# K and V projected together, and Q, as float32r products of high and low parts, in a transformer layer on eight cores

## The chip, the cores and the metric

The kernel runs on all 8 NeuronCores of one Trainium2 chip, one launch per execution. Each core has its own TensorE (matrix products), VectorE, ScalarE, GpSimd and the queues that start transfers; the profile calls them PE (PEld for the loading of the stationary operand), DVE, ACT, POOL and SP. The cores work without talking to each other, and the metric is the time of the slowest core in microseconds, less being better. Times before are the median of three runs.

## What is computed

One transformer layer on x of shape (2, 512, 512): a normalisation, grouped attention with 32 query heads and 8 key heads of 16 dimensions, rotary positions (rope), a causal softmax, an output projection, a second normalisation with residual, and a feed-forward part whose results are cut to integers.

```python
def _L0_attn_ref(hidden_states, Wq, Wk, Wv, Wo):
    q = (hidden_states @ Wq.T).reshape(bsz, q_len, NH, HD).transpose(0, 2, 1, 3)
    k = (hidden_states @ Wk.T).reshape(bsz, q_len, NKV, HD).transpose(0, 2, 1, 3)
    v = (hidden_states @ Wv.T).reshape(bsz, q_len, NKV, HD).transpose(0, 2, 1, 3)
    q = _apply_rope(q, cos, sin)
    k = _apply_rope(k, cos, sin)
    scores = jnp.einsum('bkgqd,bkvd->bkgqv', qg, k) * (1.0 / np.sqrt(HD))
    scores = jnp.where(causal[None, None, None], scores, jnp.finfo(jnp.float32).min)
    probs = jax.nn.softmax(scores.astype(jnp.float32), axis=-1).astype(dt)
    out = jnp.einsum('bkgqv,bkvd->bkgqd', probs, v)
    ...
    return out @ Wo.T
...
x = x + _layernorm(_L0_attn_ref(_layernorm(x, axis=-1), Wq, Wk, Wv, Wo), axis=-1)
x = x + _layernorm(_L0_ffn_ref(_layernorm(x, axis=-1), w_gate, w_up, w_down), axis=-1)
```

Because the feed-forward part truncates, small errors ahead of it can move a result by a whole step; the kernel therefore keeps float32 accuracy throughout, either with float32 products or with sums of float32r products of high and low parts.

## The kernel before

Four cores share one batch entry. Each core computes K and V for all 512 rows of its entry, and Q, attention and the feed-forward part for 128 of them, every fourth row. The host orders the rows so that in each of the four blocks of 128 rows the core's own are every fourth (the stride SHARE).

The order of each engine's work is written out by hand; engines meet only through semaphores. The stages that matter here, by engine:

- SP (line 287 on) starts the loads in the order x(0), the identity, x(1), wk, the rope tables, wq, wv, then the gate and up weights; ScalarE's queue starts x(2) and x(3). At line 302 SP waits until Q and V are projected and K and Q stacked and then loads the down weights (wd) over the space of x, its transpose and the projection weights.
- VectorE normalises each block (L510, L499, L503, L506), with a square root on ScalarE between (L354).
- TensorE fills its waits with products of zeros (keep_warm, L765: 11 ahead of the first transposes, 13 ahead of the second). For each block it makes four transposes (L717), ScalarE copies them to xT (L358), and `k_projection` multiplies with wk (L722) in float32. A float32 product shows as two records in the trace, a float32r product as one. Then come the two halves of Q, whose stationary operand is `xT[:, k, 0:S:SHARE]`, each 4 products of 256 columns, with the transposes of stacked K (L749) for the first two blocks between them and for the last two behind. The four V blocks are spread out: two around the first Q transposes, two inside the maxima.
- VectorE applies rope to K twice and to Q twice (L535 to L538). ScalarE copies the result as float32r into the stacks k3 and q3 (`high_stacked`, L370); the low part goes into the stack by GpSimd for K (L339) and by VectorE for Q (L545). TensorE transposes the stacks (L749, L717), and ScalarE and VectorE copy the result to kT (L384, L551) and qT (L391).
- The list ATTENTION orders TensorE's attention. "M" units (L813, L815) compute scores for row maxima, which VectorE reads (L587 to L591) with three PSUM banks in turn; six units make one pair of heads. "P" are V blocks, "Q" transposes of Q, "T" transposes of the maxima (L866), "S" the scores for the exponential, "V" the products with V.
- GpSimd clears pads at the start, clears two strips of kT once all four blocks are normalised (L334), makes the low part of the stacked K (L339), and later the low parts of the first half of the gate and up weights (L346), in pieces of 256 columns.

Of the kernel before, what the change touches and what calls it, by code (L numbers as in the profile page):

```python
# [25 lines left out]
P = 128  # L26
# [38 lines left out]
K_BANK, Q_BANK, V_BANK = (4, 5), (6, 7), 0  # L65
KT_BANK = ((1, 2), (3, 4))
QT_BANK = (5, 6, 7, 5)
# [17 lines left out]
ATTENTION = [("M", 0), ("M", 1), ("M", 2), ("P", 2), ("M", 3), ("Q", 2), ("M", 4), ("P", 3), ("M", 5), ("Q", 3), ("M", 6), ("M", 7),  # L85
# [25 lines left out]
def layer_kernel(nc, x_in, own_in, tables, wk_in, wq_in, wv_in, wo_in, gu_in, wd_in, out):  # L111
    with ExitStack() as ctx:
# [10 lines left out]
        def sem(name):  # L123
            return ctx.enter_context(nc.semaphore(name))
# [4 lines left out]
        xT, e = place("xT", [P, KD, S], F32, e)  # L129
        wk, e = place("wk", [P, KD, KV // 2], F32, e)  # L130
        wv, e = place("wv", [P, KD, KV // 2], F32, e)
        wq, e = place("wq", [P, KD, D], F32, e)
# [8 lines left out]
        wdh, _ = place("wdh", [P, NBLK, D], F32R)  # L141
# [62 lines left out]
        wk_loaded, wq_loaded, wv_loaded = sem("wk_loaded"), sem("wq_loaded"), sem("wv_loaded")  # L204
# [10 lines left out]
        xt_copied = [sem(f"xt_copied{t}") for t in range(TB)]  # L215
        k_psum, q_psum, v_psum, v_copied = sem("k_psum"), sem("q_psum"), sem("v_psum"), sem("v_copied")
# [69 lines left out]
        def _(sp):  # L286
# [16 lines left out]
            sp.wait_ge(v_psum, 1)  # L303
# [9 lines left out]
        def _(pool):  # L313
            pool.memset(warm[:, :], 0.0).then_inc(warm_ready, 1)  # L314
            pool.memset(epsc[:, :], EPS).then_inc(eps_ready, 1)
            pool.memset(kT[0:SLOT, :, 1, :].bitcast(F32), 0.0).then_inc(kt_zeroed, 1)

# [10 lines left out]
            pool.wait_ge(xn_ready, TB)  # L328
            pool.wait_ge(kt_zeroed, 1)
            pool.wait_ge(masks_ready, 2)  # L330
            for n, (rows, value) in enumerate(((slice(MROW, MROW + MROWS), 1.0), (slice(MROW, MROW + 2), 0.0))):

                pool.wait_ge(pads_ready, 6 + n)
                pool.memset(kT[rows, :, 1, :].bitcast(F32), value).then_inc(pads_ready, 1)  # L334
            pool.wait_ge(pads_ready, 8)
# [15 lines left out]
        def _(act):  # L351
# [4 lines left out]
            def copy_xT(t):  # L356
                act.wait_ge(xt_psum, t + 1)
                act.activation(xT[:, :, t * P:(t + 1) * P], blocks(t), ACT.Copy).then_inc(xt_copied[t], 1)  # L358
# [20 lines left out]
            def copy_kT(phase):  # L379
                act.wait_ge(kt_psum, phase + 1)  # L380
                act.wait_ge(kt_zeroed, 1)
                act.wait_ge(pads_ready, 8)
# [16 lines left out]
            for t in range(TB - 1):  # L399
                root(t)  # L400
            copy_xT(0)
# [15 lines left out]
            act.wait_ge(v_psum, 1)  # L417
            act.activation(vone[:, :, :, 0:HD], bank(V_BANK).rearrange("p (t g d) -> p t g d", t=TB, d=HD),
                           ACT.Copy).then_inc(v_copied, 1)
# [62 lines left out]
        def _(dve):  # L482
# [32 lines left out]

            def rope(u):
# [7 lines left out]
                else:  # L524
                    shape, o = [P, 2, NKV, HD], 2 * i
                    src = ps[:, K_BANK[i], 0:2 * P]
                    cos, sin = [tab[:, a + 2 * i * HD:a + 2 * (i + 1) * HD].rearrange("p (t d) -> p t d", d=HD).unsqueeze(2)
                                for a in (T_COSK, T_SINK)]
                    dve.wait_ge(k_psum, i + 1)
                src = src.rearrange("p (t h d) -> p t h d", t=2, d=HD)  # L530
# [16 lines left out]
            def copy_kT(phase):  # L547
                dve.wait_ge(kt_psum, phase + 1)
                dve.wait_ge(pads_ready, 8)
# [20 lines left out]
            normed(3, i3)  # L570
            rope(0)
# [140 lines left out]
        def _(pe):  # L712
# [7 lines left out]
            def project(signal, where, lhs, w, cols):  # L720
                for k in range(KD):
                    ins = pe.matmul(where, lhs(k), w[:, k, cols], start=(k == 0), stop=(k == KD - 1))  # L722
                if signal:
                    ins.then_inc(signal, 1)

            def block_of(t):
                return lambda k: xT[:, k, t * P:(t + 1) * P]

            def k_projection(t):
                pe.wait_ge(xt_copied[t], 1)  # L730
                o = t % 2 * P
                project(k_psum if t % 2 else None, ps[:, K_BANK[t // 2], o:o + P], block_of(t), wk, slice(0, KV // 2))

            def v_projection(t):
                if t == 0:
                    pe.wait_ge(wv_loaded, 16)

                    pe.wait_ge(xt_copied[0], 1)
                project(v_psum if t == TB - 1 else None, ps[:, V_BANK, t * P:(t + 1) * P], block_of(t), wv, slice(0, KV // 2))

            def k_transposes(phase):
                pe.wait_ge(k_stacked, phase + 1)

                for t in range(1, TB):
                    pe.wait_ge(xt_copied[t], 1)
# [7 lines left out]
            def q_stacked_transposes(j):  # L753

                pe.wait_ge(q_stacked, j // 2 + 1)
                if j == 3:

                    pe.wait_ge(qt_copied, 1)
# [26 lines left out]
            for i in range(2):  # L785
                if i == 1:
                    pe.wait_ge(pads_ready, 6)
                    k_transposes(0)
# [218 lines left out]
```

## Time and profile before

| | before |
|---|---|
| median of 3 runs | 99.27 us (98.64 to 100.22) |
| profiled execution | 99.39 us |
| its span on the slowest core (core 3) | 97.3 us, the other cores 94.1 to 96.9 |
| PE busy | 83.3 us, 86% of the span |
| PEld busy | 62.4 us, 64% |
| DVE busy | 69.0 us, 71% |
| ACT busy | 48.9 us, 50% |
| POOL busy | 29.4 us, 30% |
| share of PE in the chain that ended last | 69% |

The span runs from the first to the last instruction of one core; the time of an execution is longer by what lies around it. Busy times of PE are modelled from the sizes of products, which overlap, so starts are a better guide than ends: the distance of two starts is what a product costs in a row of products. A share of busy time is an average over stages, so what a change in one stage is worth is read from that stage's own rows and from the chain of waits.

### The profile page before, as it was taken

The page shows a single profiled execution, that of the slowest core. Times are in us where ns is not written, and L with a number is a line of the kernel's source. Part 1 is how long each engine was busy: PE and PEld are TensorE (multiplying, and loading weights), DVE is VectorE, ACT ScalarE, POOL GpSimd, SP SyncE. Part 2 cuts the span into 40 slices and gives each one's busy share as a digit, 9 for nine tenths or more (in the row PEclk, how much of TensorE's full clock was granted, in tenths as well). Part 3 has the DMA queues.
Part 4 walks back from the last instruction along what each step waited for, and adds up shares of the span by engine and source line. Part 5 has one row for each costly group of instructions (what it writes and reads, how often), then busy time and mean ns, then how long its engine had stood idle before and what let it go on. Part 6 is the DMA issues. An engine that isn't in the chain of part 4 may idle for free.

```text
span 97.3 us, 1489 instructions; the slowest of 8 cores (94.1 to 97.3 us)
## 1 busy us (share of the span) xinstructions
PE 83.3 (86%) x536; PEld 62.4 (64%) x536; DVE 69.0 (71%) x172; ACT 48.9 (50%) x86; POOL 29.4 (30%) x43
## 2 busy tenths in 40 slices
PE   4935999999899999999997968998999999998100
PEld 1304379999888768675375424863999998985000
DVE  4238913579975897878999977979998457170791
ACT  3201424356787859997769856952722222171010
POOL 7901086356006467969297000000000000000000
PEclk9997599999999999999999999999999999999975
DMA  1989999999999999840000000000000000000003
GB/s 13 234 254 330 278 333 308 330 343 327 340 347 339 366 303 315 287 177 0 0 0 0 7 0 0 0 0 0 0 0 0 7 0 0 0 0 0 0 0 111
DMA packets 2599, 13.02 MB, mean 134 GB/s; under 512 B 288, under 2 KB 800, under 8 KB 1696
## 3 DMA queue, kind: packets, MB, share of 16 engines
q1 hardware_dynamic: 2160, 12.27, 39.2%
q10 hardware_dynamic: 432, 0.66, 2.4%
q8 instruction: 4, 0.07, 0.2%
q14 instruction: 3, 0.02, 0.1%
HBM read 12.66 MB, written 0.26 MB: 133 GB/s over the span
## 4 chain that ended last, share of the span: by engine, by line
PE 69%; DVE 13%; ACT 6%; DMA 6%; issue 3%; DVEq 0%; ACTq 0%
PE ps L910 16%; PE ps L722 9%; PE ps L717 7%; PE ps L813 6%; PE ps L834 6%; DMA x<-x 6%; PE ps L927 6%; PE ps L848 5%; PE ps L765 4%; PE ps L890 4%; PE ps L815 2%; PE ps L866 2%; ACT probs L436 2%; PE ps L837 2%; DVE kT L551 1%
## 5 line engine op out<-in xcount | busy, mean ns | idle before, releaser
L346 POOL TENSOR_TENSOR gul<-gu_raw,guh 128x256 fp32r<-128x256 f32 x24 | 19.6, 845 | 12.2 <-ACT guh L377 12.2
L765 PE MATMUL ps<-warm 128*128 128x512 bf16 x39 | 12.5, 480 | 1.3 <-POOL warm L314 1.3
L436 ACT ACTIVATE probs<-ps 128x384 f32<-128x384 f32 (+1 forms) x24 | 11.8, 531 | 3.4 <-PE ps L837 3.2
L834 PE MATMUL ps<-qT,kT 128*128 128x256 f32 (+2 forms) x32 | 11.7, 410 | 0.0
L813 PE MATMUL ps<-kT,qT 128*128 128x256 f32 (+2 forms) x32 | 11.4, 406 | 0.0
L587 DVE TENSOR_REDUCE mx<-ps 128x1 f32<-128x512 f32 (+1 forms) x16 | 9.5, 619 | 2.3 <-PE ps L815 2.1
L765 PEld LDWEIGHTS ps<-warm 128*128 128x128 bf16 x39 | 4.6, 121 | 7.4 <-issue 4.3
L354 ACT ACTIVATE sd<-mv,epsc 128x1 f32<-128x1 f32 x7 | 2.1, 294 | 13.1 <-DVE mv L499 13.1
L834 PEld LDWEIGHTS ps<-qT,kT 128*128 128x128 f32 x32 | 6.3, 196 | 2.8 <-ACT probs L436 1.5
L613 DVE TENSOR_TENSOR wdl<-wd_raw,wdh 128x1536 fp32r<-128x1536 f32 (+1 forms) x4 | 7.3, 1831 | 0.1
L815 PE MATMUL ps<-maskb,identb 128*128 128x128 bf16 x32 | 7.4, 230 | 0.0
L837 PE MATMUL ps<-identb,maskb 128*128 128x128 bf16 x32 | 7.4, 230 | 0.0
L683 DVE SCALAR_TENSOR_TENSOR f_y<-ps,rstd,f_y 128x192 f32<-128x192 f32 (+2 forms) x8 | 2.8, 391 | 6.1 <-PE ps L910 6.1
L377 ACT ACTIVATE guh<-gu_raw 128x768 fp32r<-128x768 f32 x8 | 6.7, 842 | 0.0
L813 PEld LDWEIGHTS ps<-kT,qT 128*128 128x128 f32 x32 | 6.4, 199 | 0.0
L910 PE MATMUL ps<-gul,x2h 128*128 128x384 f32 (+2 forms) x32 | 6.3, 319 | 0.0
L848 PE MATMUL ps<-probs,vone 128*32 128x512 f32 (+3 forms) x64 | 5.6, 442 | 0.6 <-ACT probs L436 0.6
L470 ACT ACTIVATE f_y<-ps,gate_scale 128x384 f32<-128x384 f32 (+2 forms) x4 | 2.2, 548 | 7.3 <-PE ps L910 7.3
L629 DVE TENSOR_TENSOR gul<-gu_raw,guh_late 128x704 fp32r<-128x704 f32 (+1 forms) x8 | 5.8, 783 | 0.0
L535 DVE TENSOR_TENSOR rope_sum<-ps,tab 128x256 f32<-128x256 f32 x4 | 1.7, 424 | 5.5 <-PE ps L722 5.4
L377 ACT ACTIVATE guh_late<-gu_raw 128x704 fp32r<-128x704 f32 (+1 forms) x8 | 5.3, 708 | 0.0
L910 PEld LDWEIGHTS ps<-gul,x2h 128*128 128x128 f32 x32 | 5.3, 189 | 0.0
(107 smaller groups left out, 181.2 us busy)
## 6 DMA issues: line engine op xcount, KB each, us to landing
gu_raw<-gu SPq DMA_DIRECT2D x2, 1536.0 KB, 16.1
wd_raw<-wd SPq DMA_DIRECT2D x1, 2816.0 KB, 12.3
gu_raw<-gu SPq DMA_DIRECT2D x1, 1408.0 KB, 24.5
wq<-wq SPq DMA_DIRECT2D x1, 1024.0 KB, 9.9
wo_raw<-wo SPq DMA_DIRECT2D x1, 1024.0 KB, 21.2
gu_raw<-gu SPq DMA_DIRECT2D x1, 1024.0 KB, 26.8
x<-x SPq DMA_DIRECT2D x2, 256.0 KB, 6.1
x<-x ACTq DMA_DIRECT2D x2, 256.0 KB, 6.0
```

The costliest lines, as they stand in the source:

```text
L346: ins = pool.tensor_tensor(lo[:, cols], raw[:, cols], hi[:, cols], ALU.subtract)
L377: act.activation(hi, raw, ACT.Copy).then_inc(w_hi[name], 1)
L436: act.activation(probs[half][:, 2 * pair + e, o:end], ps[:, S_BANK[n % len(S_BANK)], 0:end - o], ACT.Exp, scale=float(SCALE)).then_inc(exp ...
L587: dve.tensor_reduce(m[:, qb, e:e + 1], src[:, 0:(qb + 1) * P], AX.X, ALU.max, negate=True).then_inc(max_read, 1)
L722: ins = pe.matmul(where, lhs(k), w[:, k, cols], start=(k == 0), stop=(k == KD - 1))
L765: pe.matmul(bank(WARM_BANK), warm[:, 0:P], warm[:, :], start=True, stop=True)
L813: pe.matmul(ps[:, k, o:o + n], qT[:, j, qb * P:(qb + 1) * P], kT[:, j, e, 0:n], start=True, stop=False, skip_group_check=True)
L815: ins = pe.matmul(ps[:, k, o + qb * P:o + (qb + 1) * P], identb[:, :], maskb[:, :], start=False, stop=True, skip_group_check=True)
L834: pe.matmul(ps[:, k, o:o + S - first], kT[:, j, e, kb * P:(kb + 1) * P], qT[:, j, first:S], start=True, stop=False, skip_group_check=True)
L837: ins = pe.matmul(ps[:, k, o:o + P], maskb[:, :], identb[:, :], start=False, stop=True, skip_group_check=True)
L848: ins = pe.matmul(ps[2 * HD * i:2 * HD * (i + 1), PV_BANK, kb * P:S], vone[:, kb, g, :], probs_of(half, kb)[:, i, :], start=(kb == 0), sto ...
L910: ins = pe.matmul(ps[:, GU_BANK[c % 2][which], 0:CHUNKS[c]], a[:, k, :], gu_at(w, c, k, which), start=(n == 0 and k == 0), stop=(n == 2 an ...
```

## The change

K and V get one weight array wkv of 512 x 256 and one product per block of rows. Every projection becomes a sum of three float32r products: high part of x with high part of the weights, low part of x with high, high part of x with low. The high part is ScalarE's copy to float32r. The low part of transposed x is made by VectorE (transposes in PSUM minus high part), the low parts of the weights by GpSimd (raw minus high part). The four transposes of x stand together ahead of all projections; the V blocks leave the attention list; V is copied in two parts. GpSimd clears the strips of kT at once instead of after the normalisation. PSUM banks are dealt anew, and the first transposes of stacked Q wait for the first copy of V.

```diff
-K_BANK, Q_BANK, V_BANK = (4, 5), (6, 7), 0
-KT_BANK = ((1, 2), (3, 4))
-QT_BANK = (5, 6, 7, 5)
+KV_BANK, Q_BANK = (4, 5), (6, 7)
+KT_BANK = ((1, 2), (3, 0))
+QT_BANK = (4, 6, 7, 4)
...
-ATTENTION = [("M", 0), ("M", 1), ("M", 2), ("P", 2), ("M", 3), ("Q", 2), ("M", 4), ("P", 3), ("M", 5), ("Q", 3), ("M", 6), ("M", 7),
+ATTENTION = [("M", 0), ("M", 1), ("M", 2), ("M", 3), ("Q", 2), ("M", 4), ("M", 5), ("Q", 3), ("M", 6), ("M", 7),
              ("T", 0)] + [("M", PU + u) for u in range(2, LEAD)]
...
-            sp.dma_start(wk[:, :, :], wk_in).then_inc(wk_loaded, 16)
+            sp.dma_start(wkv[:, :, :], wkv_in).then_inc(wkv_loaded, 16)
             sp.dma_start(tab[:, 0:T_EYE], tables[:, 0:T_EYE]).then_inc(tab_loaded, 16)
             sp.dma_start(wq[:, :, :], wq_in).then_inc(wq_loaded, 16)
-            sp.dma_start(wv[:, :, :], wv_in).then_inc(wv_loaded, 16)
...
             pool.memset(kT[0:SLOT, :, 1, :].bitcast(F32), 0.0).then_inc(kt_zeroed, 1)
+            for n, (rows, value) in enumerate(((slice(MROW, MROW + MROWS), 1.0), (slice(MROW, MROW + 2), 0.0))):
+                pool.wait_ge(kt_zeroed, 1 + n)
+                pool.memset(kT[rows, :, 1, :].bitcast(F32), value).then_inc(kt_zeroed, 1)
+            pool.wait_ge(kt_zeroed, 3)
...
-            pool.wait_ge(xn_ready, TB)
...
+            def low_of(lo, raw, hi, signal):
+                for k in range(KD):
+                    ins = pool.tensor_tensor(lo[:, k, :], raw[:, k, :], hi[:, k, :], ALU.subtract)
+                ins.then_inc(signal, 1)
+
+            pool.wait_ge(wkv_hi, 1)
+            low_of(wkvl, wkv, wkvh, wkv_lo)
+            for i in range(2):
+                pool.wait_ge(wq_hi, i + 1)
+                low_of(*[w[:, :, WIDE[i]] for w in (wql, wq, wqh)], wq_lo)
             for i in range(2):
                 pool.wait_ge(hi_stacked, i + 1)
...
             copy_xT(0)
             root(TB - 1)
+            act.wait_ge(wkv_loaded, 16)
+            act.activation(wkvh[:, :, :], wkv[:, :, :], ACT.Copy).then_inc(wkv_hi, 1)
             for t in range(1, TB):
                 copy_xT(t)
+            act.wait_ge(wq_loaded, 16)
+            for cols in WIDE:
+                act.activation(wqh[:, :, cols], wq[:, :, cols], ACT.Copy).then_inc(wq_hi, 1)
             high_stacked(0)
+            copy_v(0)
             high_stacked(1)
+            copy_v(1)
...
+            def low_xT(t):
+                dve.wait_ge(xt_hi[t], 1)
+                dve.tensor_tensor(xTl[:, :, t * P:(t + 1) * P], blocks(t), xTh[:, :, t * P:(t + 1) * P],
+                                  ALU.subtract).then_inc(xt_lo[t], 1)
...
+            def kv_projection(t):
+                where = ps[:, KV_BANK[t // 2], t % 2 * KV:(t % 2 + 1) * KV]
+                pe.wait_ge(xt_hi[t], 1)
                 if t == 0:
+                    pe.wait_ge(wkv_hi, 1)
+                for n, (a, w) in enumerate(((xTh, wkvh), (xTl, wkvh), (xTh, wkvl))):
+                    if n == 1:
+                        pe.wait_ge(xt_lo[t], 1)
+                    if n == 2 and t == 0:
+                        pe.wait_ge(wkv_lo, 1)
+                    for k in range(KD):
+                        ins = pe.matmul(where, a[:, k, t * P:(t + 1) * P], w[:, k, :], start=(n == 0 and k == 0),
+                                        stop=(n == 2 and k == KD - 1))
+                if t % 2:
+                    ins.then_inc(kv_psum, 1)
+
+            def q_projection(i):
+                pe.wait_ge(wq_hi, i + 1)
+                for n, (a, w) in enumerate(((xTh, wqh), (xTl, wqh), (xTh, wql))):
+                    if n == 2:
+                        pe.wait_ge(wq_lo, i + 1)
+                    for k in range(KD):
+                        ins = pe.matmul(ps[:, Q_BANK[i], 0:D // 2], a[:, k, 0:S:SHARE], w[:, k, WIDE[i]],
+                                        start=(n == 0 and k == 0), stop=(n == 2 and k == KD - 1))
+                ins.then_inc(q_psum, 1)
...
             transpose_x(0)
             transpose_x(1)
-            pe.wait_ge(wk_loaded, 16)
-            k_projection(0)
             transpose_x(2)
-            k_projection(1)
             transpose_x(3)
-            k_projection(2)
-            k_projection(3)
-            pe.wait_ge(wq_loaded, 16)
...
+            for t in range(TB):
+                kv_projection(t)
+            q_projection(0)
+            pe.wait_ge(pads_ready, 6)
+            k_transposes(0)
+            q_projection(1)
             k_transposes(1)
-            v_projection(0)
             q_stacked_transposes(0)
-            v_projection(1)
             q_stacked_transposes(1)
```

## Rows read from the trace of the kernel before

**Rows 1.** Cores: span, and mean granted clock of TensorE.
```profile
core 3: 97.3 us, clock 0.965
...
core 6: 94.1 us, clock 0.985
```

**Rows 2.** Chain of waits of core 3 in time: start us, us, what.
```profile
13.52 0.44 PE ps L717 x4
...
23.62 0.42 DVE rope_sum L535
...
28.41 0.95 PE ps L722 x8
```

**Rows 3.** Timeline of PE, core 3: start us, us, engine, line, operation, out<-in, shape, count.
```profile
20.27 1.04 PE L749 MATMUL ps<-tab,k 128*128 128x128 f32 x8
21.14 2.13 PE L722 MATMUL ps<-wq,xT 128*128 128x256 f32 x8
23.11 1.04 PE L749 MATMUL ps<-tab,k 128*128 128x128 f32 x8
```

**Rows 4.** Timeline from 18.6, 62.0 and 83.0 us: loads of the stationary operand.
```profile
18.40 1.73 PEld L722 LDWEIGHTS ps<-wq,xT 128*128 128x128 f32 x7
...
61.97 2.35 PEld L890 LDWEIGHTS ps<-wo_raw,oT 128*128 128x128 f32 x11
...
82.81 0.55 PEld L910 LDWEIGHTS ps<-gul,x2h 128*128 128x128 f32 x4
```

**Rows 5.** Groups of PEld by line and form: busy us, mean ns of one.
```profile
L910 PEld LDWEIGHTS ps<-gul,x2h 128*128 128x128 f32 x32 | 5.3, 189 | 0.0
...
L722 PEld LDWEIGHTS ps<-wq,xT 128*128 128x128 f32 x16 | 3.9, 327 | 0.0
...
L890 PEld LDWEIGHTS ps<-wo_raw,oT 128*128 128x128 f32 x16 | 3.0, 190 | 1.2 <-issue 0.8
```

**Rows 6.** ScalarE on core 3: two rows of its timeline, one of its groups.
```profile
11.40 0.29 ACT L354 ACTIVATE sd<-mv,epsc 128x1 f32<-128x1 f32 x1 [0.47 <-DVE mv L499]
...
13.99 0.60 ACT L358 ACTIVATE xT<-ps 128x512 f32<-128x512 f32 x1 [2.30 <-PE ps L717]
...
L377 ACT ACTIVATE guh<-gu_raw 128x768 fp32r<-128x768 f32 x8 | 6.7, 842 | 0.0
```

**Rows 7.** GpSimd on core 3: three rows of its timeline, and its group of the page.
```profile
12.53 3.65 POOL L334 MEMSET kT<- 4x2048 f32 x2 [4.86 <-DVE x L506]
...
21.25 2.28 POOL L346 TENSOR_TENSOR gul<-gu_raw,guh 128x256 fp32r<-128x256 f32 x3
30.15 2.11 POOL L346 TENSOR_TENSOR gul<-gu_raw,guh 128x256 fp32r<-128x256 f32 x3 [6.61 <-ACT guh L377]
...
L346 POOL TENSOR_TENSOR gul<-gu_raw,guh 128x256 fp32r<-128x256 f32 x24 | 19.6, 845 | 12.2 <-ACT guh L377 12.2
```

**Rows 8.** Timeline of VectorE, core 3: a normalising, and first reductions of three head pairs.
```profile
7.71 0.55 DVE L506 TENSOR_SCALAR x<-x,mv,rstd 128x512 f32<-128x512 f32 x1
...
27.66 1.16 DVE L587 TENSOR_REDUCE mx<-ps 128x1 f32<-128x512 f32 x2 [0.64 <-PE ps L815]
...
32.73 1.15 DVE L587 TENSOR_REDUCE mx<-ps 128x1 f32<-128x512 f32 x2
...
36.49 1.15 DVE L587 TENSOR_REDUCE mx<-ps 128x1 f32<-128x512 f32 x2
```

**Rows 9.** wk's issue in the timeline; its page row: KB, us from issue to landing.
```profile
2.10 0.43 SPq L290 DMA_DIRECT2D wk<-wk  x1
...
wk<-wk SPq DMA_DIRECT2D x1, 256.0 KB, 6.9
```

**Rows 10.** Core 3: timeline row of PE, then windows (last columns: granted clock, DMA share, GB/s).
```profile
8.40 0.94 PE L717 MATMUL ps<-tab,x 128*128 128x128 f32 x4 [2.64 <-DVE x L506]
...
8.00:9.00 1.00, 0.60 (x4) 0.63 (x5) 0.85 (x2) 0.00 (x0) 0.00 (x0) 0.79 0.96 293
...
11.00:12.00 1.00, 1.00 (x4) 0.30 (x2) 0.96 (x6) 0.29 (x1) 0.00 (x0) 0.51 0.87 248
```

More of the change, by code:

```diff
@@ L108, with layer_kernel @@
 SCALAR += [("O", 1)]
-def layer_kernel(nc, x_in, own_in, tables, wk_in, wq_in, wv_in, wo_in, gu_in, wd_in, out):
+def layer_kernel(nc, x_in, own_in, tables, wkv_in, wq_in, wo_in, gu_in, wd_in, out):
     with ExitStack() as ctx:
@@ L128, in layer_kernel @@
         x, e = place("x", [P, TB, D], F32, a_first)
[L129 to L132, printed above, removed]
+        xTh, e = place("xTh", [P, KD, S], F32R, e)
+        a_kv, a_q = e, e + 4 * KD * KV
+        wkv, e = place("wkv", [P, KD, KV], F32, a_kv)
+        wkvl, e = place("wkvl", [P, KD, KV], F32R, a_kv)
+        wq, e = place("wq", [P, KD, D], F32, a_q)
+        wql, e = place("wql", [P, KD, D], F32R, a_q)
         rope_sum, e = place("rope_sum", [P, TB + KD, P], F32, e)
@@ L140, in layer_kernel @@
         at[0] = max(e_first, e)
-        wdh, _ = place("wdh", [P, NBLK, D], F32R)
+        a_early = at[0]
+        wdh, e_wdh = place("wdh", [P, NBLK, D], F32R)
+        xTl, e = place("xTl", [P, KD, S], F32R, a_early)
+        wqh, e = place("wqh", [P, KD, D], F32R, e)
+        wkvh, e = place("wkvh", [P, KD, KV], F32R, e)
+        assert e <= e_wdh
         gu_raw, _ = place("gu_raw", [P, 2 * KD * F], F32)
@@ L214, in layer_kernel @@
         xn_ready, xt_psum = sem("xn_ready"), sem("xt_psum")
-        xt_copied = [sem(f"xt_copied{t}") for t in range(TB)]
-        k_psum, q_psum, v_psum, v_copied = sem("k_psum"), sem("q_psum"), sem("v_psum"), sem("v_copied")
+        xt_hi, xt_lo = [[sem(f"xt_{w}{t}") for t in range(TB)] for w in ("hi", "lo")]
+        wkv_hi, wkv_lo, wq_hi, wq_lo = sem("wkv_hi"), sem("wkv_lo"), sem("wq_hi"), sem("wq_lo")
+        kv_psum, q_psum, v_copied = sem("kv_psum"), sem("q_psum"), sem("v_copied")
         rope_done, hi_stacked = sem("rope_done"), sem("hi_stacked")
@@ L357, in copy_xT @@
                 act.wait_ge(xt_psum, t + 1)
-                act.activation(xT[:, :, t * P:(t + 1) * P], blocks(t), ACT.Copy).then_inc(xt_copied[t], 1)
+                act.activation(xTh[:, :, t * P:(t + 1) * P], blocks(t), ACT.Copy).then_inc(xt_hi[t], 1)
             def high_stacked(u):
@@ L570, in _ @@
             normed(3, i3)
+            for t in range(TB):
+                low_xT(t)
             rope(0)
@@ L744, in k_transposes @@
                 for t in range(1, TB):
-                    pe.wait_ge(xt_copied[t], 1)
+                    pe.wait_ge(xt_lo[t], 1)
+                if phase == 1:
+                    pe.wait_ge(xt_lo[0], 1)
                 for b, t in ((b, t) for b in range(2) for t in (2 * phase, 2 * phase + 1)):
@@ L776, in _ @@
             transpose_x(1)
[L777 to L778 removed]
             transpose_x(2)
[L780 removed]
             transpose_x(3)
[L782 to L790 removed]
+            for t in range(TB):
+                kv_projection(t)
[3 more added lines that the diff above has]
+            q_projection(1)
             k_transposes(1)
[L792 removed]
             q_stacked_transposes(0)
[L794 removed]
             q_stacked_transposes(1)
@@ L843, in times_v @@
                 if kb == 0:
-                    pe.wait_ge(*((pv_copied, 1) if half else (v_copied, 1)))
+                    pe.wait_ge(*((pv_copied, 1) if half else (v_copied, 2)))
                 for i in range(HALF):
@@ L982 @@
     wq = np.asarray(L0_attn_Wq).T.reshape(D, NPAIR, 2, G, HD).transpose(0, 1, 3, 2, 4).reshape(D, D)
-    wk, wv = [np.asarray(w).T for w in (L0_attn_Wk, L0_attn_Wv)]
+    wkv = np.concatenate([np.asarray(w).T for w in (L0_attn_Wk, L0_attn_Wv)], axis=1)
     wo = np.asarray(L0_attn_Wo).T.reshape(NKV, G, HD, D).transpose(0, 2, 1, 3).reshape(P, G, D)
@@ L991 @@
         wd[:n, i] = wdT[o:o + n]
-    shared = {"wk": by_k(wk), "wq": by_k(wq), "wv": by_k(wv), "wo": wo, "gu": np.concatenate(gu, axis=1), "wd": wd}
+    shared = {"wkv": by_k(wkv), "wq": by_k(wq), "wo": wo, "gu": np.concatenate(gu, axis=1), "wd": wd}
     in_maps = []
```

49 lines of the change are left out of this document (14 added, 35 removed).

## The prediction

> **What bounds the kernel now.** I read the cores first, then the chain of waits in order of time, then each engine's timeline between 7 and 37 us, then the single instructions that the change touches. The time is that of the slowest core, core 3, whose span is 97.3 us [rows 1]; the run around it took 99.39, so 2.1 us lie outside the span. The sum below is made against this 99.39, which is 0.12 above the median of 99.27. In the chain the reader should see that from 13.52 us on TensorE sets the pace: the transposes of x, the K blocks, Q, then the K transposes, with VectorE's rope between them [rows 2, 3]. The last rope (its first line at 23.62) leads over the stacking and the transposes of Q to the first maxima, which VectorE reads from 27.66 [rows 2, 8]. Two V blocks lie behind that point on the chain, one of them at 28.41 for 0.95 us [rows 2]. They hold up the maxima: the first pair of heads needs 32.73 - 27.66 = 5.07 us on VectorE, the second, without V between, 36.49 - 32.73 = 3.76 [rows 8]. So V's last two blocks are worth 1.31 us, and no more.
>
> **The change on TensorE.** The transposes of x now come in one go. With x(1) at 13.52 and 0.44 each [rows 2], x(3) is through at 14.84; VectorE's normalising is done by then in either kernel. Then come 4 blocks of K and V with 12 products each, float32r, 256 columns, weights read without a gap. The same shape runs in the last gate and up products: four loads start within 0.55 us, the last lasting 0.189, so one product every (0.55 - 0.189)/3 = 0.12 us [rows 4, 5]. That is 48 x 0.12 = 5.76 us, to 20.60.
>
> Q is the place where I chose. Its stationary operand is every fourth column of transposed x. Before, the eight records of a Q half were (1.73 - 0.327)/6 = 0.234 us apart, and those of the output projection, which move as many columns from a stationary operand without gaps, (2.35 - 0.190)/10 = 0.216 [rows 4, 5]. The moving work is the same, so in Q it is the load that paces, and its 0.327 us against 0.190 says so too [rows 5]. The load of a float32r operand lasts what that of a float32 one does (0.189 and 0.190, [rows 5]), so I take the strided one at 0.234 per product as before. But where float32 had 8 records a half, there are now 12: 12 x 0.234 = 2.81 us a half, against 1.97 before (21.14 to 23.11, [rows 3]). The bounds are 0.12 and 0.234 per product, 1.44 and 2.81 us a half; I take the upper one, because the row it comes from is this very access.
>
> The Trainium skill (TensorE: Matmul & The Clock Gate, LDWEIGHTS) lets a load's time depend on the number of columns alone, about 107 ns for 128. By it Q would cost 1.44 a half and the sum would be rival A's; the row of Q's loads does not agree.
>
> First half of Q: 20.60 to 23.41. K transposes, phase 0: 21.14 to 23.11 shows Q's second half behind them, and they took 21.14 - 20.27 = 0.87 [rows 3]. Now: 23.45 to 24.32 if GpSimd has delivered (below). Second half of Q: 24.32 to 27.13. Before it ended at 23.11. Its rope began 0.51 later, at 23.62, because VectorE was still copying K; that copy is now over long before, and I allow 0.2, to 27.33. The rope is 27.33 - 23.62 = 3.71 us late, and all behind it as far as the first maximum likewise, to 31.37.
>
> **The new work on the other engines, and what hides it.** ScalarE: the high parts of wkv and of the two halves of wq are three copies of 128x1024; from 0.842 for 128x768 [rows 6] I take 1.07 each, at most 1.12. wkv's copy stands behind the last square root (11.40 + 0.29) and ends at 12.8, before x(1) is transposed: hidden. Behind it are the three copies of transposed x (from 13.99, 0.60 and less, [rows 6]), to 15.7, and then wq's, to 16.8 and 17.8; TensorE wants them at 20.60 and later. Without this cover each would cost 1.1. The V copies, now two of half size behind the two K stackings, replace one; the first Q transposes wait for the first of them, which is done by 21, long before Q's stacking.
>
> VectorE: four low parts of x from PSUM, 128x512, at most twice the 0.42 of a 128x256 operation [rows 2]. They run in the time in which it waited for K; the last is over by 16.8, wanted at about 19.6.
>
> GpSimd: pieces of 128x256, 0.70 us each with VectorE quiet (2.11 for 3) and 0.76 beside it (2.28 for 3, [rows 7]). wkv's four: 12.9 to 15.7 or 15.9; the first block wants them at 14.84 + 0.96 = 15.80, so nothing or 0.1. wq's eight begin at 16.9 and the low part of the first K stacking, of the same size, is queued behind all of them, though its input is ready by about 20 (two blocks at 17.7, rope, ScalarE's copy): nine pieces end at 23.2 to 23.7. The K transposes wait for this, and TensorE gets there at 23.41. So here two engines arrive together, and I add 0.04. Were GpSimd quicker, nothing would be won.
>
> Memsets: the two of 3.65 us together [rows 7] move ahead of the others, so GpSimd clears until about 9 us. The first normalising (7.71, [rows 8]) may have to wait for one that is running; the transposes and the counted warm-up products behind it would move with it. Bounds: nothing, and 0.5 us, one of the small memsets. I take 0.2.
>
> Transfers: wkv is one transfer of twice wk's size, and wv's place is gone. wk was issued at 2.10 and landed 6.9 us later, at 9.0 [rows 9]. The queues moved 293 and 248 GB/s in two stretches of that time [rows 10], so the 256 KB more are about 1 us: wkv at 10.0, wanted at 11.7, and wq, 1.1 MB with the tables behind it, some 4 us after that, at 14.1, wanted at 15.7. Hidden. The load of wd waits for Q's stacking alone and comes out of the queue about as before, with a use only after the maxima.
>
> **The sum.** Maxima 3.71 late, less 1.31 for the V blocks that no longer interrupt them: 2.40; plus 0.2 for the memsets: 2.6. Behind the maxima nothing is changed and TensorE stays on the chain. 99.39 + 2.6 = **102.0 us**. The shorter cores (94.1, [rows 1]) would have to lose 5.8 to overtake core 3.
>
> **Rivals.** *A, not slower: Q's loads do not pace.* For it: three float32r passes are fewer columns than four of float32, 0.12 against 0.234. Against it: the spacing and the length of the old loads [rows 4, 5]. TensorE then waits for GpSimd until 23.45 all the same, so only the second half gains, 12 x 0.114 = 1.37: 100.6. It decides at 101.26 (2% over the median), where a product of Q takes 0.17.
>
> *B, the clock.* On core 3 TensorE stood still for 2.64 us before 8.40, and the granted clock then was 0.5 from about 8.6 to 12.0 [rows 10], that is 1.2 GHz. In the new order V's products no longer lie among the transposes of K and Q. Between Q's end (27.1) and the first maxima (30.8) stand only transposes, with gaps of about 1.0 and 0.8. If these gaps count singly, they are too short beside 2.64 and the clock stays. If the transposes do not help, the gap is 3.7 us and it falls while the maxima run: 3.4 us at half speed lose 1.7 us of TensorE's work. VectorE sets the pace of the maxima, so between nothing and half of it stays hidden, 0.85 to 1.7; I take 1.1 as an estimate: 102.0 + 1.1 = 103.1.
>
> The Trainium skill (TensorE: Matmul & The Clock Gate, Part 4: PE-mode transpose) says that transposes do not count as activity for the clock in the way products do. By that rule B comes true. No row of this profile has such a stretch, so it stays a rival.
>
> *C, GpSimd becomes the bound.* Over the whole run one of its pieces takes 0.845 [rows 7], in company with VectorE. Nine at that price end at 24.5, 1 us behind TensorE: 103.0. Against it: rope has only two sums of SBUF operands in this time.
>
> **How the numbers follow.** Forecast 0.55 (its own range 101.4 to 102.6, from the bounds of the memsets, the GpSimd pieces and the rope's start); A 0.18; B 0.13; C 0.09; the remaining 0.05 for something that I have not seen, of which 0.03 faster. The range that holds 8 in 10 runs from A's lower end to B: 100.4 to 103.4. About 2% either way, 97.3 to 101.3, is what a measurement of this kernel can tell from no change. Faster 0.03; within 2%: A and the lowest of the forecast, 0.22; slower 0.75.
>
> **What would show it.** In the new profile: the K and V products 0.12 us apart and through near 20.6 on a core like core 3; Q's loads at 0.33 us and its products 0.23 apart (A: 0.12); the K transposes beginning where Q's first half ends, with GpSimd's K low part ending within 0.3 of it (C: a wait of 1 us there); first maxima near 31.4 and the first pair of heads done in 3.8 instead of 5.1; a granted clock of 1.00 from 20 to 40 us (B: 0.5 near 29 to 33). I am wrong if Q takes under 2 us a half, or if the start of the maxima moves by less than 3 us.

## The result, and the profile after

The changed kernel takes 103.92 us (median of 4 runs, 103.86 to 104.23) where the kernel before, beside it on the same chip, takes 99.44: a ratio of 1.0485, 95% interval 1.0416 to 1.0554. The sign was forecast, the size was not: 102.0 us, with a range to 103.4. Ratios here and below leave out the few executions in which the cores of a die ran at a lower clock and took some per cent longer; the times given are medians of all. The profiled execution took 103.97 us with a span of 101.7 on core 6, 4.4 us more than core 3 had before [rows 1].

First the cores:

```profile
core 1: 99.1 us, clock 0.988
...
core 3: 101.5 us, clock 0.940
...
core 6: 101.7 us, clock 0.940
```

Even the shortest core lost 5.0 us against the shortest of before (94.1, [rows 1]), and the slowest ones have a lower mean clock than any core had. Then the chain of waits of core 6 in order of time (start us, us, what), which answers to [rows 2]:

```profile
7.57 1.33 DVE x L529
...
10.12 4.95 PE ps L809 x13
15.07 1.31 PE ps L750 x12
16.38 5.75 PE ps L765 x48
22.13 2.80 PE ps L777 x12
...
25.98 2.83 PE ps L777 x12
...
28.83 0.42 DVE rope_sum L566
...
32.88 1.16 DVE mx L620 x2
```

Between the transposes of x(1) and the first maximum this is the forecast: 48 products of K and V in 5.75 us, two halves of Q in 2.80 and 2.83, the last rope at 28.83. But the transposes begin at 15.07 where they began at 13.52 [rows 2], and ahead of them stand a normalising of 1.33 us (0.55 in [rows 8]) and 13 warm-ups of 4.95. VectorE's and GpSimd's timelines of core 6 show why the first of these is so long, and what happens at the other end of the stretch; the single row between them is VectorE's on core 3 before:

```profile
7.57 1.32 DVE L529 TENSOR_SCALAR x<-x,mv,rstd 128x512 f32<-128x512 f32 x1
...
36.43 0.64 DVE L633 TENSOR_TENSOR ms<-mx,ms 128x8 f32<-128x8 f32 x1
37.00 1.14 DVE L620 TENSOR_REDUCE mx<-ps 128x1 f32<-128x512 f32 x2
```

```profile
32.64 0.17 DVE L600 TENSOR_TENSOR ms<-mx,ms 128x8 f32<-128x8 f32 x1
```

```profile
3.09 3.65 POOL L326 MEMSET kT<- 4x2048 f32 x2
6.80 0.16 POOL L329 MEMSET k<- 128x64 f32 x1
...
8.22 0.39 POOL L334 MEMSET ms<- 128x144 f32 x2
...
13.49 2.78 POOL L343 TENSOR_TENSOR wkvl<-wkv,wkvh 128x256 fp32r<-128x256 f32 x4 [4.22 <-ACT wkvh L423]
...
18.14 5.98 POOL L343 TENSOR_TENSOR wql<-wq,wqh 128x256 fp32r<-128x256 f32 x8 [1.87 <-ACT wqh L428]
24.08 1.43 POOL L354 TENSOR_TENSOR k<-rope_sum,k 128x256 fp32r<-128x256 f32 x2
...
34.94 2.11 POOL L361 TENSOR_TENSOR gul<-gu_raw,guh 128x256 fp32r<-128x256 f32 x3 [7.17 <-ACT guh L392]
```

The two strips now end at 6.74 (3.09 + 3.65), and the pads follow back to back until 8.61 (8.22 + 0.39). Before, the last pad was over at 4.78, and GpSimd idle when x(0) came:

```profile
4.41 0.37 POOL L323 MEMSET ms<- 128x144 f32 x2
```

The normalising, issued at 7.57, ends at 8.89. On cores 0, 3 and 4 it is issued at 7.08, 7.40 and 6.77 and ends at the same 8.88 to 8.89; on the four cores where x(0) came sooner it is issued at 5.53 to 5.91 and ends at 7.02, with the strips. So a late one does not wait for one memset, but until GpSimd's queue has its next gap, a wait for a semaphore. TensorE's timeline after, then one row of core 3 before, then the granted clock after (the column behind POOL's) by windows:

```profile
9.04 1.09 PE L750 MATMUL ps<-tab,x 128*128 128x128 f32 x4 [3.82 <-DVE x L529]
9.92 5.16 PE L809 MATMUL ps<-warm 128*128 128x512 bf16 x13
```

```profile
9.13 4.39 PE L765 MATMUL ps<-warm 128*128 128x512 bf16 x13
```

```profile
7.00:9.00 2.00, 0.00 (x0) 0.00 (x0) 1.48 (x2) 0.29 (x1) 2.00 (x7) 0.63 0.99 300
9.00:11.00 2.00, 1.96 (x7) 1.30 (x8) 1.79 (x6) 0.37 (x2) 0.27 (x2) 0.50 1.06 342
11.00:14.00 3.00, 3.00 (x8) 1.06 (x7) 2.81 (x8) 1.94 (x4) 0.51 (x1) 0.50 1.02 314
...
28.00:33.00 5.00, 3.49 (x25) 2.77 (x24) 3.43 (x9) 2.94 (x7) 0.00 (x0) 1.00 0.97 329
```

TensorE stood idle for 3.82 us instead of 2.64 [rows 10]. The granted clock was 0.5 (1.2 GHz) until 14.3 us, where before it was back at 12.0. Between 28 and 33, where rival B saw it fall, it was 1.00, on the other cores too.

### The profile page after: what moved, and what is told of

Its sections match the earlier page's. It is cut to its first block, busy times and chain, and to the rows that moved or that the text cites. A ratio compares the mean times of both kernels' runs of the same rounds, so it can differ in the third digit from the quotient of the medians.

```text
span 101.7 us, 1488 instructions; the slowest of 8 cores (99.1 to 101.7 us)
## 1 busy us (share of the span) xinstructions
PE 84.5 (83%) x528; PEld 63.0 (62%) x528; DVE 72.3 (71%) x176; ACT 51.3 (50%) x90; POOL 38.3 (38%) x55
## 4 chain that ended last, share of the span: by engine, by line
PE 67%; DVE 14%; ACT 7%; DMA 5%; issue 2%; DVEq 0%; ACTq 0%
PE ps L944 15%; PE ps L765 6%; PE ps L777 6%; PE ps L870 6%; PE ps L961 5%; PE ps L750 5%; DMA x<-x 5%; PE ps L884 5%; PE ps L849 5%; PE ps L809 5%; PE ps L924 4%; DVE mx L620 2%; PE ps L900 2%; ACT probs L459 2%; PE ps L873 2%
## 5 line engine op out<-in xcount | busy, mean ns | idle before, releaser
L343 POOL TENSOR_TENSOR wql<-wq,wqh 128x256 fp32r<-128x256 f32 x8 | 6.0, 784 | 1.9 <-ACT wqh L428 1.9
L750 PE MATMUL ps<-tab,x 128*128 128x128 f32 x16 | 2.6, 311 | 3.8 <-DVE x L529 3.8
```

The source lines that it names most:

```text
L750: ins = pe.transpose(ps[0:n, k, i * P:(i + 1) * P], a, identf)
```

## Experiments: is it the start?

My theory after this reading (T): what is missing in the forecast is the start, through the moved strips. Its rival (R): the projections alone cost 4.4 us, and the late start is a late x. The kernel before was run beside each kernel on the same chip; ratios are to that.

**The strips left out.** The lines of the strip memsets go, and the waits for them count to 1.

```diff
-            for n, (rows, value) in enumerate(((slice(MROW, MROW + MROWS), 1.0), (slice(MROW, MROW + 2), 0.0))):
-                pool.wait_ge(kt_zeroed, 1 + n)
-                pool.memset(kT[rows, :, 1, :].bitcast(F32), value).then_inc(kt_zeroed, 1)
-            pool.wait_ge(kt_zeroed, 3)
```

> The changed kernel without the two strip memsets on GpSimd that the change moved to the front (the rows of kT that carry the subtracted maxima keep the zeros of the first memset, so the maxima are not taken off the scores). Theory T, the start: the extra loss is the first normalise waiting behind GpSimd's queue of memsets, which the moved strips lengthen. Then the queue is through about 3.5 us sooner, the first normalise takes 0.55 us again instead of 1.3 to 2.1, TensorE's first transpose moves from 9.04 to 8.2 or earlier on the late cores, and the time falls by 0.8 to 1.9 us, to 102.0 to 103.1. Rival R, the projections alone cost 4.4 us and the late start is only a late x: time stays at 103.7 to 104.2.

Measured: 102.97 us, ratio 1.027 (1.020 to 1.034). VectorE and TensorE of its core 3, where x(0) came nearly as late as on core 6 above:

```profile
7.41 0.55 DVE L524 TENSOR_SCALAR x<-x,mv,rstd 128x512 f32<-128x512 f32 x1
```

```profile
8.11 1.09 PE L745 MATMUL ps<-tab,x 128*128 128x128 f32 x4 [2.95 <-DVE x L524]
8.99 3.87 PE L804 MATMUL ps<-warm 128*128 128x512 bf16 x13
12.69 1.47 PE L745 MATMUL ps<-tab,x 128*128 128x128 f32 x12
```

The normalising is back at 0.55, the transposes of x(1) begin at 12.69, and the time is 0.95 less than 103.92, as T had it. It is still 1.2 above the forecast without its 0.2 for the memsets, 101.8. The ratio of 1.027 comes closer to 101.8 / 99.39 = 1.024 only because the kernel before took longer on this chip (99.38 to 100.75). A part of what is left shows on the longest core, 1:

```profile
16.44 0.74 PE L760 MATMUL ps<-wkvl,xTh 128*128 128x256 f32 x4 [0.98 <-POOL wkvl L338]
```

TensorE waits 0.98 us for the low part of wkv, for which the forecast had nothing or 0.1.

**The strips moved, alone.** The kernel before with nothing but these memsets moved to the front.

```diff
             pool.memset(kT[0:SLOT, :, 1, :].bitcast(F32), 0.0).then_inc(kt_zeroed, 1)
+            for n, (rows, value) in enumerate(((slice(MROW, MROW + MROWS), 1.0), (slice(MROW, MROW + 2), 0.0))):
+                pool.wait_ge(kt_zeroed, 1 + n)
+                pool.memset(kT[rows, :, 1, :].bitcast(F32), value).then_inc(kt_zeroed, 1)
+            pool.wait_ge(kt_zeroed, 3)
...
-            pool.wait_ge(xn_ready, TB)
```

> The kernel before, with one part of the change alone: the two strip memsets moved from behind the normalising to the front of GpSimd's queue. Theory T: the part costs by itself; on cores where x(0) is there only behind 6.8 us the first normalise waits for the queue (1.3 to 2.1 us long instead of 0.55), T0 starts at 9.0, and a second stretch of granted clock 0.5 can follow: 0.6 to 1.4 us, 100.0 to 100.9, a ratio of 1.006 to 1.014. Rival R (VectorE waits for one memset at most, and the start has slack): 99.2 to 99.6, a ratio of 0.997 to 1.002.

Measured: 101.10 us, ratio 1.013 (1.004 to 1.022). On its core 7:

```profile
7.39 1.49 DVE L502 TENSOR_SCALAR x<-x,mv,rstd 128x512 f32<-128x512 f32 x1
```

```profile
9.03 1.09 PE L713 MATMUL ps<-tab,x 128*128 128x128 f32 x4 [2.83 <-DVE x L502]
9.90 4.89 PE L761 MATMUL ps<-warm 128*128 128x512 bf16 x13
```

Cores 0, 3, 5 and 7, whose first normalising was held up until 8.9, have spans of 98.1 to 99.9; the others 94.4 to 95.6. The move costs 1.3% with nothing else changed, and the interval excludes R's 1.002: T again, though 101.10 is 0.2 above its range of times. The granted-clock column of core 7 reads 1.00 all through, yet its 13 warm-ups take 4.89 us, where core 1 needs 2.97: the column can miss a slow stretch that the distance of the products shows.

**Is it the clock?** 22 warm-ups ahead of the first transposes instead of 11, in the changed kernel and in the one before.

```diff
-WARM_LOAD, WARM_WO, WARM_NORM = (11, 13, 0, 0), (3, 2), 10
+WARM_LOAD, WARM_WO, WARM_NORM = (22, 13, 0, 0), (3, 2), 10
```

> The changed kernel with 22 warm-up products ahead of the first transposes instead of 11, so that TensorE stands still for at most 1.5 us there instead of 3.8 on the late cores. Theory T says that the stretches at granted clock 0.5 from 7.5 to 14.3 us come from that standstill and cost about 2.4 us (13 warm-ups 5.2 us long instead of 2.8): x(1) is transposed near 12.3 instead of 14.9, the late cores become like the others (spans 99.1 to 99.6) and the time is 101.3 to 102.2, with the granted clock 1.00 from 7 to 20 us. Rival R (the clock at the start is hidden behind the loads and the wait for GpSimd's low part of wkv): 103.6 to 104.2.

> The kernel before with 22 warm-up products instead of 11, nothing else changed. Theory T: its slowest core (97.3) had a stand of 2.64 us ahead of the first transposes and a granted clock of 0.5 in 8.6 to 12.0, the others (94.1 to 95) had none; without the stand the slowest core becomes like them, and the time falls from 99.4 to 96.4 to 97.6. Rival R (that core is late by its loads, the clock costs nothing): 99.0 to 99.6.

Measured: changed 102.66 us, ratio 1.024 (1.017 to 1.031); before 98.95, ratio 0.984 (0.975 to 0.994). TensorE of core 7 of the changed one, where x(0) is still normalised late:

```profile
9.03 0.63 PE L750 MATMUL ps<-tab,x 128*128 128x128 f32 x4 [0.83 <-DVE x L529]
9.49 2.97 PE L809 MATMUL ps<-warm 128*128 128x512 bf16 x13
12.30 1.50 PE L750 MATMUL ps<-tab,x 128*128 128x128 f32 x12
...
16.20 0.74 PE L765 MATMUL ps<-wkvl,xTh 128*128 128x256 f32 x4 [1.46 <-POOL wkvl L343]
```

The first transposes stand at 9.03 as before, but the idle time is 0.83, the granted clock is 1.00 from 7 to 16 us on all eight cores of both kernels, the 13 warm-ups take 2.97, and x(1) comes at 12.30 instead of 14.91. The time fell less than theory T had it (102.66 against 101.3 to 102.2). The last row tells why: with the clock whole, TensorE is so early that it stands 1.46 us for GpSimd's low part of wkv. In the changed kernel this wait lay hidden under the slow clock on core 6; on core 1 it was there (1.44). So the two losses don't add. In the kernel before, which has no such wait, no core is left above 96.0 us in the profile: with one number changed it is 1.6% faster, the only one here that beats both kernels, if by less than 2%. Its time of 98.95 lies above T's 96.4 to 97.6 and just below the rival's 99.0 to 99.6. One reason is the price of the warm-ups: on its longest core, 0, x(0) is normalised at 6.23 (5.68 + 0.55), but the first transposes begin behind the warm-ups at 8.63.

**The pads later.** The six pad memsets behind the low part of wkv, where GpSimd had a gap; a complete kernel.

```diff
             low_of(wkvl, wkv, wkvh, wkv_lo)
+            pool.memset(k3[:, :, :, MROW:MROW + 2].bitcast(F32), 1.0).then_inc(pads_ready, 1)
...
```

> The changed kernel, complete, with the six pad memsets moved behind the low part of wkv, into a gap of GpSimd of about 1.8 us. Theory T: the queue in front of the first normalise now ends with the strips and the two mask casts, near 7.5 us, so late cores normalise in 0.55 and the time falls as without the strips, by 0.8 to 1.9 us; the pads may push the low parts of wq back by up to 0.3, so 102.0 to 103.3. Rival R (the projections alone): 103.7 to 104.2. Rival P (GpSimd is the bound behind 16 us, so that anything put there costs): slower than 104.2.

Measured: 103.46 us, ratio 1.031 (1.023 to 1.040), between the theories. The late normalisings are back at 0.55 to 0.65, but on its core 2 (rows of GpSimd, then of TensorE):

```profile
17.99 5.98 POOL L337 TENSOR_TENSOR wql<-wq,wqh 128x256 fp32r<-128x256 f32 x8
```

```profile
24.76 1.06 PE L791 MATMUL ps<-tab,k 128*128 128x128 f32 x8 [0.60 <-issue]
```

On a core whose clock is whole GpSimd has no gap: the low parts of wq start behind the pads, and TensorE waits 0.60 ahead of the K transposes. What the front of the queue won, its middle gave back.

## Experiments: the projections and the maxima

These were run on two other chips, the changed kernel once more among them.

> The changed kernel as it is, once more, on the chip of the three runs beside it, so that these can be set against it. Both theories: 103.5 to 105.0; cores on which x(0) is normalised behind GpSimd's memsets begin T0 at 9.0 and have their granted clock at 0.5 for one or two stretches behind it.

Measured: 103.76 us, ratio 1.044 (1.036 to 1.053), with spans up to 101.9 on a core with two slow stretches. The kernel before varies more (98.65 to 100.04 here); in its profile the two longest cores, 3 and 7, are the two whose granted clock was lowered at the start. Among kernels with 22 warm-ups, whose clock is whole at the start, I compare the times, also between chips, as the changed kernel took 103.92 and 103.76 on two of them.

**Q without gaps in its operands.** 22 warm-ups, and ScalarE copies the core's own columns of transposed x together.

```diff
+            act.activation(xqh[:, :, :], xTh[:, :, 0:S:SHARE], ACT.Copy).then_inc(xq_ready, 1)
+            act.activation(xql[:, :, :], xTl[:, :, 0:S:SHARE], ACT.Copy).then_inc(xq_ready, 1)
...
-                        ins = pe.matmul(ps[:, Q_BANK[i], 0:D // 2], a[:, k, 0:S:SHARE], w[:, k, WIDE[i]],
+                        ins = pe.matmul(ps[:, Q_BANK[i], 0:D // 2], a[:, k, :], w[:, k, WIDE[i]],
```

> The changed kernel with 22 warm-ups, and the stationary operands of Q copied by ScalarE into tiles without gaps (two copies of 128x512 behind the high parts of wq), so that only the access pattern of Q's weight loads is different. Theory S (the strided load paces Q, 0.234 per product against 0.12): the products are 0.12 apart, a half is 1.44 instead of 2.81; the first half then ends about when GpSimd's first K low part does, so nearly all of 2 x 1.37 is gained: 102.7 less 2.2 to 2.8, 99.9 to 100.5 (101.3 if the first half has to wait for GpSimd). Rival (something else paces Q, the moving weights or the three passes): the products stay 0.23 apart and the time is 102.3 to 103.2.

Measured: 101.61 us, ratio 1.025 (1.016 to 1.033). The groups of loads, in the changed kernel (core 6) and in this one:

```profile
L777 PEld LDWEIGHTS ps<-wqh,xTl 128*128 128x128 f32 x8 | 2.1, 329 | 0.0
```

```profile
L787 PEld LDWEIGHTS ps<-wqh,xql 128*128 128x128 f32 x8 | 1.1, 191 | 0.0
```

A load takes 191 ns instead of 329, the products come 0.12 us apart, and Q ends at 25.0 instead of 27.5 on cores that start alike. So the stride paces Q: theory S. The Trainium skill's rule that a load's time follows from its columns alone (TensorE: Matmul & The Clock Gate, LDWEIGHTS) is not borne out by this pair: 128 columns either way. Of the 2.5 us won on TensorE 1.05 come out, and 101.61 lies above the 99.9 to 100.5 of theory S. VectorE now sets the pace behind Q: on core 6 its copies of K last from 24.45 to 25.75, and only then, at 25.79, the last rope begins. And there is a new loss, seen in the granted clock of core 6, beside core 1:

```profile
27.00:29.00 2.00, 1.09 (x8) 0.86 (x8) 1.94 (x5) 1.90 (x4) 0.00 (x0) 1.00 1.00 344
29.00:31.00 2.00, 1.77 (x8) 1.24 (x9) 1.31 (x3) 1.97 (x4) 0.00 (x0) 0.66 0.97 330
```

```profile
29.00:31.00 2.00, 1.55 (x9) 1.09 (x9) 1.36 (x3) 1.98 (x3) 0.00 (x0) 1.00 0.98 322
```

On cores 2, 3, 6 and 7 the clock falls under the first maxima, and the first pair takes 4.8 us (29.88 to 34.71 on core 6) instead of 4.1. That is rival B, in a kernel whose Q is quicker.

**Products into the idle stretch.** The same kernel with 8 warm-ups more between the transposes of K and of Q.

```diff
             k_transposes(1)
+            pe.wait_ge(v_copied, 2)
+            keep_warm(8, KV_BANK[1])
             q_stacked_transposes(0)
```

> The kernel with 22 warm-ups and Q's gapless operands, and 8 warm-up products more between the K transposes of the second half and the first Q transposes, where TensorE stood idle for 1.6 us (25.85 to 27.46). In that kernel four of eight cores had the granted clock at 0.5 from about 28 to 32 us, under the first maxima, after a stretch with nothing but transposes, and the first pair then took 4.6 to 4.9 us instead of 4.1. Theory B (the stretch without products lets the clock fall): with products in it the clock stays at 1.00 on all cores, the first pair takes 4.1 us, and the time falls by 0.5 to 0.9, to 100.7 to 101.1. Rival (the fall comes from something else, the maxima themselves or the start): the clock falls all the same and the time stays within 0.3 of 101.6.

Measured: 101.56 us, ratio 1.017 (1.005 to 1.029). The clock is 1.00 on all eight cores from 20 to 35 us (core 7 below), and the first pair takes 4.11 everywhere:

```profile
29.00:31.00 2.00, 1.32 (x10) 0.80 (x8) 1.33 (x3) 1.98 (x4) 0.00 (x0) 1.00 0.94 316
```

So the fall that B named is shown, and it stays away with products in the stretch. The median did not move by the 0.5 that I expected; the slowest core of this profile had its second block of x 0.7 us later than core 6 of the run above. The worth can be read from the first maximum to the end of the span: 99.3 - 29.88 = 69.4 us on core 6 above, 98.7 - 29.98 = 68.7 on its core 1, whose clock stayed whole, and 99.3 - 30.57 = 68.7 on core 7 here. So the fall costs 0.7 us. The 8 products also fill idle time, 1.61 of the 2.3 us in which TensorE stood still in the stretch, so it stays open whether the fall needs the transposes to count for nothing or follows the idle time.

**Q in float32 again.**

```diff
-                for n, (a, w) in enumerate(((xTh, wqh), (xTl, wqh), (xTh, wql))):
+                for k in range(KD):
+                    ins = pe.matmul(ps[:, Q_BANK[i], 0:D // 2], xTh[:, k, 0:S:SHARE].bitcast(F32), wq[:, k, WIDE[i]], ...
```

> The changed kernel with 22 warm-ups, and Q made in float32 again from the high part of transposed x and wq itself, 8 products a half (the low part of x is left out of Q; ScalarE's and GpSimd's parts of wq are gone). Theory (the forecast's sum): the records are 0.234 apart as before, a half lasts 1.97 instead of 2.81, so 2 x 0.84 = 1.7 us are gained: 100.7 to 101.4. Rival P (GpSimd's eleven microseconds of low parts are what holds the K transposes and the second half): freeing GpSimd gives more, under 100.3. Rival R (Q is not on the path): 102.3 to 103.0.

Measured: 100.81 us, ratio 1.016 (1.009 to 1.022), 1.85 less than 102.66, as the forecast's sum has it. Q's first half on core 6, as in [rows 3]:

```profile
20.09 2.12 PE L768 MATMUL ps<-wq,xTh 128*128 128x256 f32 x8
```

**The third pass later.** First the two passes with the high part of wkv for all blocks, then the third. The sums of two blocks then stand open at once in one PSUM bank, so K and V are not those of the reference in this run; the products, their number and their waits are those meant.

```diff
-            for t in range(TB):
-                kv_projection(t)
+            for passes in ((0, 1), (2,)):
+                for t in range(TB):
+                    kv_projection(t, passes)
```

> The changed kernel with 22 warm-ups, and the K and V products in another order: first the two passes with the high part of wkv for all four blocks, then the four blocks of the third pass, so that TensorE needs GpSimd's low part of wkv 2.9 us later. Theory L (with the clock whole, the wait for that low part, which ends at 14.5 to 16.1, is what comes next, 1.4 to 1.7 us of TensorE on every core): the wait goes, KV ends 5.8 us behind its start, and the time falls by 1.0 to 1.6, to 101.0 to 101.7; part is given back where the first K low part, queued behind wq's eight pieces, is now later than Q's first half. Rival (GpSimd's queue sets the start of the second half whatever KV does): 102.4 to 103.0.

Measured: 101.64 us, ratio 1.025 (1.018 to 1.032): 1.0 less than 102.66, as theory L had it. K and V end at 19.5 instead of 21.0 on the late cores, Q at 26.5 instead of 27.5: a third of the gain is given back to the wait for K's low part.

**The mended losses together.** 22 warm-ups, gapless operands, the filled stretch, and the third pass of blocks 0 and 2 (one open sum in each bank) behind their other passes; the strips stay at the front.

```diff
+            for t, passes in ((0, (0, 1)), (2, (0, 1)), (0, (2,)), (2, (2,)), (1, (0, 1, 2)), (3, (0, 1, 2))):
+                kv_projection(t, passes)
```

> The changed kernel with all of its found losses taken away together: 22 warm-ups, the third pass of the K and V blocks 0 and 2 moved behind their other passes (so that GpSimd's low part of wkv is wanted 1 us later), gapless operands for Q, and 8 warm-ups between the transposes. By the theory KV ends near 20.0 on the late cores, Q's first half near 21.5, GpSimd's K low part near 22.4, the second half near 24.8, the first maxima are read near 29 instead of 32.9, and the time is 99.6 to 100.6, no better than the kernel before (99.44), since GpSimd's and ScalarE's low and high parts still delay K. Rival (the float32r form pays once its losses are gone): under 98.9.

Measured: 101.97 us, ratio 1.019 (1.008 to 1.030), above the 99.6 to 100.6 expected; spans 97.0 to 98.6, but 99.6 on a core that had x(0) only at 7.4 us. GpSimd and TensorE of core 6:

```profile
21.42 0.92 POOL L358 TENSOR_TENSOR k<-rope_sum,k 128x256 fp32r<-128x256 f32 x1
```

```profile
22.44 1.06 PE L802 MATMUL ps<-tab,k 128*128 128x128 f32 x8 [1.09 <-issue]
```

TensorE stands 1.09 us ahead of the K transposes for GpSimd's low part, which starts behind eight pieces of wq, 0.58 after its input (ScalarE's copy, until 20.84) is there. Another 0.46 us of the wait for wkv's low part is left. Here the wait of rival C is there, though not by slower pieces (5.81 us for eight): TensorE comes earlier, GpSimd is the bound, and in this order of work the form does not pay.

**GpSimd quiet during the first pair.**

```diff
+            pool.wait_ge(max_split, 1)
             for name in GU_EARLY:
```

> The changed kernel with GpSimd's low parts of the gate and up weights held back until the maxima of the first pair have been split, nothing else changed. Theory V (the part of V's 1.31 us that did not come back, 0.36, is VectorE waiting in its two-input step at the end of the pair for a running GpSimd piece): that step takes 0.17 instead of 0.64 us, the first pair 3.65 to 3.8 instead of 4.1, and the time falls by 0.3 to 0.45 unless the weights come late. Rival (the maxima are paced by TensorE's products and VectorE's reductions themselves): the pair stays at 4.0 to 4.1 and the time within 0.15.

Measured: 103.46 us, ratio 1.036 (1.027 to 1.045). VectorE and GpSimd of core 0:

```profile
36.57 0.17 DVE L634 TENSOR_TENSOR ms<-mx,ms 128x8 f32<-128x8 f32 x1
36.66 1.15 DVE L621 TENSOR_REDUCE mx<-ps 128x1 f32<-128x512 f32 x2
...
40.37 0.66 DVE L634 TENSOR_TENSOR ms<-mx,ms 128x8 f32<-128x8 f32 x1
40.95 1.15 DVE L621 TENSOR_REDUCE mx<-ps 128x1 f32<-128x512 f32 x2
```

```profile
36.82 8.32 POOL L362 TENSOR_TENSOR gul<-gu_raw,guh 128x256 fp32r<-128x256 f32 x12 [11.13 <-DVE ms L634]
```

The first pair takes 36.66 - 33.05 = 3.61 us, and the step at its end 0.17: theory V. But the second pair, now beside GpSimd, takes 4.29 where it took 3.76, with 0.66 for the same step. The two together are 7.9 in either kernel: the wait moved. From the first maximum to the end of the span it is 101.7 - 33.05 = 68.65 us here and 101.7 - 32.88 = 68.82 on core 6 of the changed kernel. So at most 0.2 of the 0.3 to 0.5 by which the median is below 103.76 and 103.92 come from this edit, and where the rest comes from is not shown.

## Why the prediction was wrong, point by point

| from [rows 2, 8] to the chain of after | forecast | measured |
|---|---|---|
| transposes of x(1) | +0.2 | 15.07 - 13.52 = +1.55 |
| from there to the first maximum | +3.71 | (32.88 - 15.07) - (27.66 - 13.52) = +3.67 |
| first pair of heads | -1.31 | (37.00 - 32.88) - 5.07 = -0.95 |
| sum | +2.6 | +4.27, of 4.4 between the spans |

- **The step that failed** is the memsets: "Bounds: nothing, and 0.5 us, one of the small memsets. I take 0.2." The mechanism was named, the normalising waiting behind a memset with the transposes and counted warm-ups behind it. Its bound was wrong twice. The wait is for the queue up to its next gap, 0.8 to 1.6 us (1.32 to 2.12 less 0.55); the first transposes begin 0.64 later (9.04 against 8.40). And the longer standstill was followed by 6.8 us at half clock on TensorE instead of 3.4, which makes the other 0.9 of the 1.55; I had listed the old stretch in [rows 10] but not joined it to this step. The strips moved alone cost 1.3%; left out, 0.95 of the 1.9 us between forecast and result come back.
- **K and V, Q, the K transposes**: 0.12 and 0.234 us a product as forecast, rope at 13.76 behind the transposes of x(1) (forecast 13.81). Taking Q's spacing from the old rows of the same access, and not from the column count, was right; rival A fell.
- **GpSimd** was in time on core 6 only because TensorE was late: wkv's low part came at 16.27 (13.49 + 2.78), not at 15.9, and was wanted at about 17.2. On the four cores with their clock whole (1, 2, 5 and 7) it held TensorE up by 1.44 to 1.46 us, and with the strips left out by 0.98 on the longest core. So "nothing or 0.1" is the second term that failed, hidden by the first: I worked the sum for one core, on which this wait does not show.
- **V's worth** was mis-sized, 0.95 for 1.31: the two-input step at the end of the pair took 0.64 beside GpSimd's pieces, where it took 0.17 before.
- **Rival B** did not happen in the changed kernel (1.00 from 14.3 us on), with 3.5 us of nothing but transposes from 28.8 to 32.3. It happened where Q was quicker and the stretch was 4.3 us (24.98 to 29.23), and cost 0.7 us there, less than my 0.85 to 1.7.

The losses are shown as far as they were taken away one by one. Why the clock fell on just four of the seven cores with like timelines stays open.

## What to carry to other kernels

Work that is moved to the front of an idle engine is not free: ask which queue it now stands back to back with, which other engine's instructions wait for that queue, and whether a counted wait (warm-ups, a clock) turns a short delay into a long one. Work the sum for the slowest and for the fastest core, since a loss on one hides a wait that the other shows. And when a faster stage empties an engine of products, look at the granted clock of the next stage.

## What the runs showed of the hardware

- VectorE's normalising, with one SBUF input, does not get in between back-to-back memsets of GpSimd: it ended 0.28 us behind the end of the strips (6.74 to 7.02) or of the pads (8.61 to 8.89), at each of which GpSimd waits for a semaphore. The Trainium skill (SBUF — State Buffer, Who interferes with whom) has the two engines share a port pair that one instruction holds for its whole length against VectorE's two-port operations. The rows agree that VectorE is held up, but the wait here lasted over as many as six instructions (core 4, issued at 6.77).
- A VectorE instruction with two SBUF inputs of 128x8 elements took 0.17 us with GpSimd idle and 0.64 to 0.66 beside its subtractions, in whichever pair of heads these ran. The Trainium skill (SBUF — State Buffer, Who interferes with whom) has such an instruction contend with a GpSimd instruction that reads SBUF. The rows agree.
- The granted clock fell from 1.00 to 0.50 behind 4.3 us in which TensorE made only transposes and stood idle for 2.3, on four of the seven cores with this stretch, and on none with 8 products in it. The Trainium skill (TensorE: Matmul & The Clock Gate, Part 4: PE-mode transpose) has transposes not count as activity in the way of products. These two runs agree but do not prove it, since the products also filled the idle time; the changed kernel, with 3.5 us of transposes at 1.00, does not decide it.
- Two sums open at once in one PSUM bank did not both survive; with one in each bank they did. So the Trainium skill has it too (PSUM — Partial Sum Buffer, The four PSUM rules): the start of the second sum makes the next product of the first overwrite instead of add.
